# Attention's turn in another order: scores ahead of statistics on VectorE, the wh copy ahead of the exponentials on ScalarE

## What was changed

ScalarE copies `wh` of graph n before the exponentials of n-1, not after them. VectorE begins its turn with `leaky(n)`, ahead of the statistics of n-3 and the affine step of n-13. No instruction is added or removed, and no wait is changed.

```diff
                 for n in range(B + 5):
+                    if n < B:
+                        keep_wh(n)
                     if 0 <= n - 1 < B:
                         exponentials(n - 1)
-                    if n < B:
-                        keep_wh(n)
                     if 0 <= n - 1 < B:
                         keep_p_t(n - 1)
...
                 for n in range(B + 13):
                     m = n - 3
+                    if n < B:
+                        leaky(n)
                     if 0 <= m < B:
                         dve.wait_ge(out_kept, m + 1)
...
                     if n >= 13:
                         affine(n - 13)
-                    if n < B:
-                        leaky(n)
```

## The computation

```python
Wh = jnp.matmul(h, W)                        # h = layernorm(x)
s1 = jnp.einsum('bnf,f->bn', Wh, a1)
s2 = jnp.einsum('bnf,f->bn', Wh, a2)
e = s1[:, :, None] + s2[:, None, :]
e = jnp.where(e > 0, e, ALPHA * e)
e = jnp.where(adj > 0, e, NEG)
attention = jax.nn.softmax(e, axis=2)
h_prime = jnp.matmul(attention, Wh)
mu = jnp.mean(h_prime, axis=-1, keepdims=True)
var = jnp.mean(jnp.square(h_prime - mu), axis=-1, keepdims=True)
hn = (h_prime - mu) / jnp.sqrt(var + EPS) * gamma + beta
return jax.nn.gelu(hn, approximate=False)
```

## Baseline

| what | us |
|---|---|
| profiled execution, its own time | 3329.38 |
| its span | 3327.8 |
| attention, first normalising to last graph's wh copy | 2290.42 to 2487.03 |
| start of the wh copy of graph 12 | 2356.82 |
| ScalarE in a turn: two exponentials / wh copy / copy of p_t / copy of output / two normalisings / copy of y_t | 0.91 / 0.35 / 0.58 / 0.38 / 0.89 / 0.37 |
| ScalarE: one table load (Sqrt or Exp) | 1.28 |
| VectorE in a turn: statistics / affine / two sums / leaky maximum / row maximum | 0.49 / 0.60 + 0.61 / 0.87 / 0.69 / 0.69 |
| TensorE in a turn, quick: wh / scores / turn y / turn p | 0.69 / 0.60 / 0.38 / 0.66 |
| TensorE in a turn, slow: wh / scores / turn y / turn p | 1.23 / 1.06 / 0.63 / 1.12 |
| GpSimd: mask of one graph | 2.35 |

### One profiled run, no edit

One profiled execution on the slowest core, in us unless ns is written; L12 is line 12 of the kernel. 1 busy time (PEld: TensorE's weight loads), 2 busy tenths in 40 slices (PEclk: granted clock), 3 DMA queues, 4 the chain that ended last, 5 costly groups with the idle time before them and its releaser, 6 DMA issues. The chain is left out here.

```text
span 3327.8 us, 59314 instructions
## 1 busy us (share of the span) xinstructions
PE 2548.8 (77%) x17102; PEld 2169.4 (65%) x17102; DVE 1968.1 (59%) x7147; ACT 1349.2 (41%) x3993; POOL 882.6 (27%) x880
## 2 busy tenths in 40 slices
PE   5864999156589489999999659993662998958877
PEld 4663988155489377777777659992551774447777
DVE  5675455343635868888888833554556992246623
ACT  3422776111169352222222136662542662224333
POOL 0117755300163400000000276455321330032100
PEclk9966999577589799999999579996765998968799
DMA  4331444200434223333331223332100221000044
GB/s 127 125 120 70 138 118 118 71 0 0 114 92 129 71 86 104 106 116 125 123 130 55 75 90 113 100 104 65 42 23 11 95 97 40 0 16 0 0 125 132
DMA packets 249451, 271.82 MB, mean 82 GB/s; under 512 B 41332, under 2 KB 202100, under 8 KB 249204
## 3 DMA queue, kind: packets, MB, share of 16 engines
q1 hardware_dynamic: 227444, 222.67, 21.3%
q0 software_dynamic: 21760, 46.18, 4.6%
HBM read 183.81 MB, written 81.27 MB: 80 GB/s over the span
## 5 line engine op out<-in xcount | busy, mean ns | idle before, releaser
L644 ACT ACTIVATE top_hidden<-top_ps_up,top_b_up 128x128 f32<-128x128 f32 x960 | 274.4, 369 | 101.4 <-PE top_ps_up L573 95.5
L1512 PE MATMUL _scan_ps_reset_candidate<-x,ident 128*128 128x256 f32 (+1 forms) x822 | 262.4, 404 | 1.8 <-PEq L84 1.8
L573 PE MATMUL top_ps_up<-top_rows_t,top_w_up_here 128*128 128x128 f32 x1920 | 257.2, 278 | 0.7 <-ACT top_rows_t L627 0.5
L581 PE MATMUL top_ps_out<-top_w_down,top_hidden 128*128 x1920 | 253.5, 275 | 2.5 <-ACT top_hidden L644 1.5
L522 POOL DMA_INDIRECT top_rows_back<-sorted_out,top_slot x192 | 189.5, 987 | 204.8 <-DMA sorted_out<-top_out 122.5
L500 POOL IOTA top_expert_number_int<- 128x8 int32 x2 | 0.3, 137 | 902.0 <-POOLq L84 902.0
L573 PEld LDWEIGHTS top_ps_up<-top_rows_t,top_w_up_here 128*128 128x128 f32 x1920 | 236.4, 194 | 1.8 <-ACT top_rows_t L627 1.5
L581 PEld LDWEIGHTS top_ps_out<-top_w_down,top_hidden 128*128 128x128 f32 x1920 | 233.5, 192 | 3.3 <-issue 3.3
L813 DVE TENSOR_TENSOR top_out<-top_ps_out,top_b_down 128x128 f32<-128x128 f32 x240 | 69.4, 289 | 224.2 <-PE top_ps_out L581 224.2
L573 PE MATMUL glu_ps_up<-glu_rows_t,glu_w_up_here 128*128 128x128 f32 x1408 | 190.1, 279 | 5.0 <-DVE glu_hidden L803 3.9
L573 PEld LDWEIGHTS glu_ps_up<-glu_rows_t,glu_w_up_here 128*128 128x128 f32 x1408 | 173.3, 194 | 7.0 <-ACT glu_rows_t L627 4.2
(11 more groups left out here) (490 smaller groups left out, 6732.4 us busy)
## 6 DMA issues: line engine op xcount, KB each, us to landing
recur_adj_adj<-adj_band_scaled SPq DMA_DIRECT2D x32, 896.0 KB, 4.5
slice_weights<-make_sw SPq DMA_DIRECT2D x32, 512.0 KB, 2.6
spread_sw<-slice_weights SPq DMA_DIRECT2D x32, 512.0 KB, 3.6
recur_scan_push_adj<-in_push_adj SPq DMA_DIRECT2D x62, 256.0 KB
top_rows<-sorted_in SPq DMA_DIRECT2D x120, 128.0 KB
sorted_out<-top_out SPq DMA_DIRECT2D x120, 128.0 KB
recur_adj_adj<-in_far_adj SPq DMA_DIRECT2D x28, 512.0 KB, 4.1
sorted_in<-zeros SPq DMA_DIRECT2D x16, 720.0 KB
```

The source lines that it names most:

```text
L573: last = nc.tensor.matmul(ps_u[n % 2][:, c * P:(c + 1) * P], w_here[n % 2][:, c * P:(c + 1) * P], g_t[n % 2][:], start=True, stop=True)
L581: last = nc.tensor.matmul(ps_o[n % 2][:, 0:D], hid[n % 3][:, c * P:(c + 1) * P], wd[:, bass.ds(expert[n] * (HC * D) + c * D, D)], start=c ...
L644: last = nc.scalar.activation(hid[n % 3][:, c * P:(c + 1) * P], ps_u[n % 2][:, c * P:(c + 1) * P], ACT.Relu, bias=bu[:, bass.ds(expert[n] ...
L1512: return nc.tensor.matmul(out, lhs, rhs, start=start, stop=stop, skip_group_check=True)
```

## Timing with the edit

The kernel now needs 0.85% less time.

The changed kernel takes 3303.11 us, the median of 3 runs (3299.04 to 3303.86), against 3327.93 us before: 24.8 us less by the medians. The ratio is 0.9915, 95% interval 0.9901 to 0.9929. The profiled execution took 3299.04 us, the quickest of the three, so differences between the profiles are a few us larger than those between medians.

The account below looks back on a forecast made before the run. The prediction took a TensorE and ScalarE loop to bound attention at 5.5 us a turn. Late turns 18 us less, early 5 more, last exponentials 2 sooner: together 15 us less, 3313 us, range 3303 to 3325.

Parts of the forecast that it names:

- The main cause of the gain: Attention: VectorE's scores of graph n run beside ScalarE's exponentials of n-1, so VectorE leaves the 6.47 us loop.
- the new loop of TensorE and ScalarE: Attention turn: wh copy 0.35, exponentials to output copy 2.55, normalise, y_t copy and score product about 1.85: 4.75 us.
- the turn of 5.5 us: Attention: each ordinary turn, early or late, was taken as 5.5 us, with TensorE's clock at about 0.8.
- the first 12 turns: Early attention turns: 12 x 5.5 = 66 us against 61 before, 5 us more.
- The two prices: Attention turn: 4.75 us with TensorE at full clock, 6.0 to 6.5 us at half clock.
- The clock: TensorE in attention: granted clock about 0.8 in the denser new turns, against 0.67 in late turns before.
- The table loads: ScalarE in attention: Sqrt's and Exp's loads, 1.28 us each, fall on the loop, about 2.5 us in each of three turns.
- the late stretch: The 19 late attention turns: 19 x 5.5 + 7.5 = 112 us against 130.2, 18 us less.
- The tail: End of attention: the last graph's exponentials come 2 us sooner after its wh copy.
- The rival that fell: TensorE's clock stays at half, every attention turn costs 6.5 us: 3343 us; chance of slower 0.05.

## Afterwards

### Why the prediction was right and wrong

**The main cause of the gain, right in kind.** The prediction said that VectorE's statistics and affine step leave the dependency loop. They do, and that is the cause of the gain: with VectorE's half alone (the scores ahead of the statistics and the affine step, ScalarE as before) the kernel takes 68 us less (3264.18 us, ratio 0.9796). With ScalarE's half alone (the wh copy ahead of the exponentials) it gets slower (3339.03 us, ratio 1.0015). In the changed kernel ScalarE no longer waits for the row maximum at all, and a late turn falls from 6.47 us to 4.62 where TensorE has its full clock.

**Why only 25 of the 68 us came.** With VectorE's half in place, ScalarE's half takes the rest back. The exponentials now stand behind the wh copy, which needs TensorE's product of the y_t that ScalarE copied last in its turn before. In the profiles the stretch from the first to the last wh copy is 129.8 us with VectorE's half alone and 168.2 us with both. Two kernels between these two split the 38.4 us, taken in this order: a bare wait for that product ahead of the exponentials, with the copy left in its old place, lengthens the turn from 3.79 to 4.35 us and the stretch by 14.4 us. The copy's own 0.27 us a turn (4.35 to 4.62) and the table loads that come to lie behind it add 13.3 us. TensorE's falling to half clock adds the last 10.7 us, which three transposes a turn, with unused results and put into TensorE's idle time, won back. The second step was not split further by a run; by the lengths of the turns in the two traces 0.27 us in 31 turns is 8.4 us, the turns around the Sqrts cost 6.9 us more, and the first turns and those with the variance give 2 us back. The prediction named the new loop of TensorE and ScalarE and priced it at 4.75 us at full clock (measured 4.62). It did not ask which half of the change makes that loop.

**The step that failed: the turn of 5.5 us.** The prediction took a turn as 4.75 us at full clock and 6.0 to 6.5 at half, chose 5.5 us between them, and so made the first 12 turns 5 us dearer than before. They took 59.6 us, 4.97 each, and were 1.3 us cheaper. Late turns without a Sqrt near them took 65.3 us for 13, 5.02 each. The two prices themselves were near: 4.62 us, and 6.34 us for a turn at half clock throughout (wh copy at 2370.11 to that at 2376.45), with an output product of 2.06 us and transposes of the exponentials of 1.12. But few turns were like that. Mostly the granted clock changed within a turn, and one such turn (wh copy at 2434.70 to that at 2440.13) was 5.43 us, with an output product of 1.61 us and transposes of 0.66. The clock was not what was wrong: taken as about 0.8, it was 0.76 over the stage and 0.80 in late turns. What was too dear is the turn that was made of it.

**The table loads, too cheap.** Right in mechanism: they were hidden and came onto the loop. The first load, Sqrt's, delays the copy of `y_t` and with it the wh product; the second, Exp's, stands between the wh copy and the exponentials. They were priced at 2.5 us for each of three Sqrt; the two turns around each took 14.4 us, 4.4 more than two ordinary ones, and with Identity in place of Sqrt, which needs no loads, the stretch is 14.5 us shorter, 4.8 for each. The two loads are 2.56 us of it; the rest goes with what follows, the product that starts late and the clock at half afterwards. By luck this hid a part of the failed step in the late stretch: 6.2 us too much in its ordinary turns and 2.7 too little around the Sqrts, so that 112 us were forecast and 108.5 measured.

**The tail, too small.** The prediction had the last exponentials 2 us sooner after their wh copy. They are 2.8 us sooner, and the pipeline's emptying after them, whose turns also had VectorE in the loop, another 2.3 us: 5.1 in all.

**The sum.** Forecast: late 18 less, early 5 more, tail 2 less, together 15 less. Measured in the profile: late 21.7, early 1.3, tail 5.1, together 28.1 less. Direction and mechanism held; the median of 3303.11 us lies at the very low end of the forecast range, and the gain by ratio (0.9915, 28 us) lies beyond it. The early turns are the largest part, 6.3 us of the 13 that were missing, and the failed step is the cause of it.

**The rival that fell.** The prediction's way to slower was TensorE at half clock in every turn, 6.5 us each. The clock alternated instead, rose in late turns from 0.67 to 0.80, and the ordinary turn was 5.0 us.

### What to carry to other kernels

When a change reorders two engines, draw the loop of waits for each half by itself: a half that looks like mere tidying can put another engine's round trip in front of the step that the other half has just freed. On an in-order engine, what is ready (here the exponentials, whose maximum in a late turn had been there for 1.7 us) goes ahead of what must still be made elsewhere, so that the making is hidden behind it. Work hidden behind a long wait, such as a table load, has to be priced again once that wait is gone.

### What the hardware showed that was not expected

Filling TensorE's idle time in the changed kernel with three useless transposes of the identity, 0.49 us a turn in a wait of 1.04 us of which 0.72 stayed, raised the granted clock of the attention stage from 0.76 to 0.90 and saved about 11 us. The Trainium skill, "TensorE: Matmul & The Clock Gate", Part 1, says that the array's default state is throttled and that activity releases it; these traces agree, as the added work brought the higher clock. TensorE's waits in the unfilled kernel were mostly about 1 us long or less, and it fell to half clock nonetheless.

The kernel with VectorE's half alone needs no filling: its clock is 0.93, with the same wait of 1.04 us in every turn but turns of 3.79 us. With the bare wait added to it the clock is 0.93 as well, at turns of 4.35 us. Between that and the whole change at 4.62 us lies the step to 0.76. At full clock TensorE waits a second time in a turn, for the exponentials: 0.62 us in the whole change, 0.35 with the bare wait, not at all with VectorE's half alone. Which of this brings the clock down is not shown.
